# Blocked softmax and triangular solve: leaf transposes split into four tasks, the inverse transposed ahead of the gather, three buffers of exponentials, the shift turned one unit later

### Which function is being tuned?

```python
logits = jnp.einsum('bhqd,bhkd->bhqk', q, k) * scale
probs = jax.nn.softmax(logits + causal_mask, axis=-1)
L = jnp.eye(s, dtype=probs.dtype) - jnp.tril(probs, -1)
rhs = jnp.diagonal(probs, axis1=-2, axis2=-1)[..., None] * v
A = jax.scipy.linalg.solve_triangular(L, rhs, lower=True)
attn_output = A.transpose(0, 2, 1, 3).reshape(b, s, HID)
return attn_output @ Wd.T + bd
```

### Which lines change?

The four leaf transposes of a block become four tasks, one after each second unit of the plan. The inverse is transposed ahead of the gather and not behind the first right side; the weighting of the values becomes a task of its own at the start of the chain and writes straight into `rhs`, so that `rhs_v` goes. The exponentials `probs` get a third buffer. `turn_shift` of block p + 2 comes one unit later. Half of the first block of queries is loaded on ScalarE's DMA queue, and each load issues its six parts of one batch, then those of the other.

```diff
-        units += ahead[:1] + [Task("turn_shift", p)] + ahead[1:4] + own(p) + ahead[4:5] + [Task("leaves", p)]
+        units += ahead[:1] + [Task("turn_shift", p)] + ahead[1:4] + own(p) + ahead[4:5]
+        units += [Task("leaves", p, 0), Task("leaves", p, 1), Task("leaves", p, 2), Task("leaves", p, 3)]
...
-            return units + [Task("log", p + 2)] + last[:2] + [Task("turn_shift", p + 2)] + last[2:]
+            return units + [Task("log", p + 2)] + last[:3] + [Task("turn_shift", p + 2)] + last[3:]
...
     def chain(p):
-        first = [Task("gather", p), Task("turn_u", p)] if p % TPB else [Task("start", p)]
-        rest = [Task("inverse", p), Task("leaf", p, 0)]
+        if p % TPB:
+            events = [Task("weigh", p), Task("inverse", p), Task("gather", p), Task("turn_u", p), Task("leaf", p, 0)]
+        else:
+            events = [Task("weigh", p), Task("inverse", p), Task("leaf", p, 0)]
         for q in range(3):
-            rest += [Task("partial", p, q), Task("leaf", p, q + 1)]
-        return first + rest
+            events += [Task("partial", p, q), Task("leaf", p, q + 1)]
+        return events
...
-        n, begun = len(units), len(events) - 8
-        at = [3, 5] if begun == 2 else [3]
-        at += [6, 6] + [6 + (n - 6) * k // 6 for k in range(1, 7)]
-        if n < 12:
+        n = len(units)
+        at = [1, 2, 3, 5, 6] if p % TPB else [3, 6, 6]
+        at += [6 + (n - 6) * k // 6 for k in range(1, 7)]
+        if n < 15:
             at = [0] * len(events)
...
-            if m == 7 and n >= 12 and p % TPB < TPB - 1:
-                plan.append(Task("leaves", p + 1))
+            if m in (7, 9, 11, 13) and n >= 15 and p % TPB < TPB - 1:
+                plan.append(Task("leaves", p + 1, (m - 7) // 2))
...
-        probs = sb("probs", [P, 2, SEQ])
+        probs = sb("probs", [P, 3, SEQ])
...
-        own_prob = sb("own_prob", [P, HEADS2])
+        own_prob = sb("own_prob", [P, 2, HEADS2])
...
+                def weigh_values(p):
                     dve.wait_ge(m["own_grown"], p + 1)
+                    at_least(dve, m["rows_done"], 4 * p)
...
-                def take_leaves(p):
+                    weights = own_prob[:, p % 2].unsqueeze(2).broadcast_to([P, HEADS2, HD])
+                    dve.tensor_tensor(rhs[:], v, weights, ALU.mult
+                                      ).then_inc(m["v_weighted" if p % NB else "rhs_ready"], 1)
+
+                def take_leaves(p, q):
+                    r = rows_of(q)
...
+                            last = dve.tensor_tensor(rhs[:, h], u, rhs[:, h], ALU.add)
...
             def _(act):
+                load_q(act, 0, 1)
...
-                    at_least(act, m["multiplied"], PAST[t] - 2)
-                    act.activation(probs[:, PAST[t] % 2], room(t), ACT.Exp).then_inc(m["expd"], 1)
+                    at_least(act, m["multiplied"], PAST[t] - 3)
+                    act.activation(probs[:, PAST[t] % 3], room(t), ACT.Exp).then_inc(m["expd"], 1)
```

More of the change, by code:

```diff
@@ L1054, in softmax_and_solve @@
         outer = sb("outer", [P, 256])
-        rhs_v = sb("rhs_v", [P, 2, HEADS2, HD])
         u_T = sb("u_T", [P, 8, P])
@@ L1123, in slot_of, with load_q @@
             return ps_p[c * LEAF:c * LEAF + HD, GROUP[p, g] % SLOTS, :]
+        src = k_source(parts)
+        def load_q(eng, p, b2):
+            half, i = p // NB, p % NB
+            for n in range(NSLOT):
+                eng.dma_start(q_blk[n * HD:(n + 1) * HD, p % 3, b2 * NH:(b2 + 1) * NH, :],
+                              src[SLOTS_Q[n], 0, half * 2 + b2][:, :, i * P:(i + 1) * P]
+                              ).then_inc(q_loaded[p % 3], 16)
         with nc.Block() as blk:
@@ L1127, in _ @@
             def _(sp):
[L1128 to L1136, removed]
                 def shift_rows(p):
@@ L1142, in shift_rows @@
                                      shift_parts[:, s]).then_inc(m["shift_in"], 16)
-                for p in range(3):
-                    load_q(p)
+                load_q(sp, 0, 0)
+                for p in (1, 2):
+                    for b2 in range(2):
+                        load_q(sp, p, b2)
                 shift_rows(0)
@@ L1150, in _ @@
                         sp.wait_ge(m["scored"], LAST["any", p])
-                        load_q(p + 3)
+                        for b2 in range(2):
+                            load_q(sp, p + 3, b2)
                     if p % NB + 2 < NB:
@@ L1170, in _ @@
                     pool.wait_ge(m["eye_step"], 2 * p + 2)
-                    pool.wait_ge(m["leaves_in"], p + 1)
+                    pool.wait_ge(m["leaves_in"], 4 * (p + 1))
                     for k in range(LEAF - 1):
@@ L1215, in split_shift @@
                                       ).then_inc(m["parts_ready"], 1)
+                def weigh_values(p):
                     dve.wait_ge(m["own_grown"], p + 1)
+                    at_least(dve, m["rows_done"], 4 * p)
                     v = a_half(p).rearrange("p (h d) -> p h d", d=HD)
-                    dve.tensor_tensor(rhs_v[:, p % 2], v, own_prob[:].unsqueeze(2).broadcast_to([P, HEADS2, HD]),
-                                      ALU.mult).then_inc(m["v_weighted"], 1)
-                def take_leaves(p):
+                    weights = own_prob[:, p % 2].unsqueeze(2).broadcast_to([P, HEADS2, HD])
[3 more added lines that the diff above has]
+                    r = rows_of(q)
                     dve.wait_ge(m["expd"], LAST["own", p])
                     at_least(dve, m["leaf_step"], p * STEPS)
[L1224 to L1228, removed]
+                    dve.transpose(leaf[r].rearrange("p i j -> p (i j)"),
+                                  own_T[p % 2][r, :, r].rearrange("p h i -> p i h")).then_inc(m["leaves_in"], 1)
                 def take_inverse(p):
@@ L1254, in first_side @@
                 def first_side(p):
[L1255 to L1265, removed]
+                    dve.wait_ge(m["v_weighted"], gathers(p))
+                    dve.wait_ge(m["u_turned"], gathers(p))
+                    for x in range(2):
+                        h = slice(x * NH, (x + 1) * NH)
+                        u = room(Task("gather", p))[:, 512 * x:512 * (x + 1)].rearrange(
+                            "p (h w) -> p h w", w=LEAF)[:, :, 0:HD]
+                        last = dve.tensor_tensor(rhs[:, h], u, rhs[:, h], ALU.add)
                     last.then_inc(m["rhs_ready"], 1)
@@ L1294, in _ @@
                     elif t.kind == "leaves":
-                        take_leaves(t.p)
+                        take_leaves(t.p, t.a)
                     elif t.kind == "inverse":
@@ L1301, in _ @@
                         add_past(t)
-                    elif t.kind in ("turn_u", "start"):
+                    elif t.kind == "weigh":
+                        weigh_values(t.p)
+                    elif t.kind == "turn_u":
                         first_side(t.p)
@@ L1328, in own_probability @@
                     act.wait_ge(m["own_logged"], p + 1)
-                    at_least(act, m["v_weighted"], p)
-                    act.activation(own_prob[:], own_log[:], ACT.Exp).then_inc(m["own_grown"], 1)
+                    at_least(act, m["rows_done"], 4 * (p - 2) + 1)
+                    act.activation(own_prob[:, p % 2], own_log[:], ACT.Exp).then_inc(m["own_grown"], 1)
                 def own(t):
@@ L1335, in own @@
                     if t.p > 1:
-                        act.wait_ge(m["leaves_in"], t.p - 1)
+                        act.wait_ge(m["leaves_in"], 4 * (t.p - 1))
                     act.activation(own_T[t.p % 2][:, 8 * t.a:8 * t.a + 8, :].rearrange("p h q -> p (h q)"), room(t),
@@ L1428, in products @@
                             mm = pe.matmul(slot_of(t.p, h0 + x), a_of(t.p, j0 + y, h0 + x),
-                                           probs[:, PAST[past] % 2, at:at + P],
+                                           probs[:, PAST[past] % 3, at:at + P],
                                            start=(j0 + y == 0 and (h0 + x) % 8 < 4),
```

### Where does the old version spend its time?

How to read it: one execution, slowest core, us unless ns; L and a number is a source line. 1 busy time by engine, 2 the same in 40 slices (tenths; PEclk the granted TensorE clock), 3 DMA queues, 4 the chain that set the end, 5 groups by cost and what they waited for, 6 DMA issues and landing times. The chain is left out here.

```text
span 2719.3 us, 51138 instructions
## 1 busy us (share of the span) xinstructions
PE 2134.6 (78%) x20792; PEld 1389.7 (51%) x20792; DVE 1413.2 (52%) x2978; ACT 1017.1 (37%) x1954; POOL 861.3 (32%) x1440
## 2 busy tenths in 40 slices
PE   6998789995644367887875467788887699999996
PEld 4666545553423245554544344554466466666664
DVE  5777633324545376667642476666744433333332
ACT  2222111111212446667754456667762122222220
POOL 2444401113322455434431556434432200000000
PEclk9999989997877555666776556666777799999998
DMA  2000010002276200010136110000002200000001
GB/s 85 2 1 1 1 35 0 0 0 105 68 111 104 20 14 14 14 14 2 14 50 69 14 14 14 14 14 2 2 3 69 74 0 1 0 0 0 0 0 62
DMA packets 92505, 68.59 MB, mean 25 GB/s; under 512 B 56483, under 2 KB 83619, under 8 KB 92163
## 3 DMA queue, kind: packets, MB, share of 16 engines
q1 hardware_dynamic: 88736, 59.08, 11.0%
q10 hardware_dynamic: 3555, 6.49, 1.7%
HBM read 43.99 MB, written 20.97 MB: 24 GB/s over the span
## 5 line engine op out<-in xcount | busy, mean ns | idle before, releaser
L1318 ACT ACTIVATE att_ps_s<-att_ps_s,att_neg_max 128x256 f32<-128x256 f32 (+7 forms) x512 | 365.8, 720 | 251.1 <-DVE att_neg_max L1189 250.6
L1387 PE MATMUL att_ps_s<-k_all,att_q_blk 96*128 96x512 bf16 (+3 forms) x768 | 302.3, 493 | 109.2 <-ACT att_ps_s L1318 86.2
L1189 DVE TENSOR_REDUCE att_neg_max<-att_ps_s 128x1 f32<-128x640 f32 (+7 forms) x352 | 346.1, 1026 | 60.0 <-PE att_ps_s L1390 57.5
L1175 POOL TENSOR_TENSOR att_outer<-att_leaf,att_inverse 128x31 f32<-128x31 f32 (+15 forms) x496 | 252.5, 509 | 280.0 <-DVE att_leaf L1226 242.3
L1179 POOL TENSOR_TENSOR att_inverse<-att_inverse,att_outer 128x31 f32<-128x31 f32 (+15 forms) x496 | 268.2, 541 | 38.9
L1841 PE MATMUL moe_ps_y<-moe_w,moe_hT 128*128 128x256 f32 x1152 | 262.1, 381 | 3.1 <-DVE moe_hT L1728 3.1
L1739 DVE SCALAR_TENSOR_TENSOR moe_acc<-moe_ps_y,moe_comb,moe_acc 128x256 f32<-128x256 f32 x256 | 106.2, 477 | 288.4 <-PE moe_ps_y L1841 288.4
L1841 PEld LDWEIGHTS moe_ps_y<-moe_w,moe_hT 128*128 128x128 f32 x1152 | 219.3, 191 | 64.7 <-issue 32.5
L1825 PE MATMUL moe_ps_h<-moe_xT,moe_w 128*128 128x512 f32 x512 | 233.0, 598 | 0.0
L1343 ACT ACTIVATE att_probs<-att_ps_s 128x1024 f32<-128x1024 f32 x168 | 170.9, 1026 | 147.0 <-PE att_ps_p L1428 86.8
L1415 PE MATMUL att_ps_s<-att_q_blk,k_all 99*128 99x128 bf16 x1792 | 176.5, 263 | 36.8 <-issue 11.9
(11 more groups left out here) (216 smaller groups left out, 3604.1 us busy)
## 6 DMA issues: line engine op xcount, KB each, us to landing
qk_parts<-rot_stage SPq DMA_DIRECT2D x8, 1536.0 KB, 5.9
att_q_blk<-qk_parts SPq DMA_DIRECT2D x192, 64.0 KB, 4.0
k_all<-qk_parts ACTq DMA_DIRECT2D x24, 256.0 KB, 22.6
k_all<-qk_parts SPq DMA_DIRECT2D x24, 256.0 KB, 11.4
x_rest<-x_sb SPq DMA_DIRECT2D x1, 4096.0 KB, 18.5
x_sb<-x_rest SPq DMA_DIRECT2D x8, 512.0 KB, 4.5
moe_w<-in_L_ffn_w SPq DMA_DIRECT2D x16, 256.0 KB, 5.0
out_x<-x_sb SPq DMA_DIRECT2D x4, 1024.0 KB, 8.4
```

The source lines that it names most:

```text
L1175: pool.tensor_tensor(t, leaf[:, k + 1:LEAF, k].unsqueeze(2).broadcast_to([P, below, w]), inverse[:, k, 0:w].unsqueeze(1).broadcast_to([P, ...
L1189: dve.tensor_reduce(neg_max[:, t.p % 2, t.a:t.a + n], room(t).rearrange("p (n w) -> p n w", n=n)[:, :, 0:W], AX, ALU.max, negate=True).the ...
L1318: last = act.activation(out, out, ACT.Exp, bias=neg_max[:, t.p % 2, h:h + 1], accum_out=total[:, t.p % 2, h:h + 1])
L1387: mm = pe.matmul(out[:, c:c + w], q_blk[0:KROWS, p % 3, h, :], k_all[0:KROWS, h, c:c + w], start=True, stop=not own)
```

### How long did it take before?

| | us |
|---|---|
| median of 3 runs (2712.91 to 2724.31) | 2716.16 |
| profiled execution | 2721.11 |
| its span | 2719.3 |
| 1050 to 1200 us: TensorE, VectorE, ScalarE, GpSimd busy | 119.38, 100.33, 96.37, 70.43 |
| 900 to 1050 us: the same | 81.54, 89.63, 77.50, 97.23 |
| granted TensorE clock, mean of the run | 0.799 |
| granted clock, 1050 to 1200 us | 0.61 |

### What was predicted before the run?

The solve was taken to be bound by hand-overs between engines following one plan, none of them full. Terms 33 + 12 + 8 + 4 - 9 = 48 us gave 2668 us, range 2638 to 2698 us.

### Faster or slower?

Change in run time: +0.37%.

The median is 2725.48 us (2717.93 to 2738.03, 20 runs) against 2716.68 us before (2710.30 to 2724.31, 20 runs). The ratio is 1.0037, 95% interval 1.0025 to 1.0048: slower by a little over a third of a per cent. The profiled execution after took 2736.22 us (span 2734.4), 10.7 us above its median, that of before 2721.11 us, so the two traces differ by 15.1 us where the medians differ by 8.8.

A forecast was written before the change was run, and what follows sets the result against it.

The forecast's parts named there:

- GpSimd's later start: In three or four blocks without slack, last leaf lands later, VectorE waits for the inverse ahead of gather's sum: 9 us lost.
- The inverse ahead of the gather: In a dozen blocks the transpose waits about 1.1 us behind the first right side; moving it ahead gives some 12 us.
- The leaf transposes as four tasks: In the solve, TensorE's ten waits behind the block of leaf transposes, 40.3 us, should nearly go: 33 us gained.
- The later shift: Shift turned one unit later in the solve meets part of its 57.4 us of waits: 8 us gained.
- the queries on two queues: Loading the first queries on two queues takes perhaps 4 us of their 22.0 us wait.
- The strongest way to be slower: GpSimd's inverse late in most blocks, VectorE stands ahead of the gather, each losing a few microseconds net: about 2735 us; slower 0.05.

### Why was the prediction wrong?

The forecast was 2668 us, 48 us less than before; the kernel took 2725.48 us, 9 us more.

**The main cause.** In five of the sixteen row blocks (1, 2, 9, 10 and 15: the first two behind the start of each half of the batch, and the last of all) the change makes GpSimd's inversion of the leaves set the time, and it puts more work into that chain at both ends. The four leaf transposes, spread over six units of the plan, reach GpSimd later; the sum behind the gather, now queued on VectorE behind the inverse, comes after GpSimd and no longer beside it. In the two traces these five blocks went from 275.4 to 320.6 us, +45.2 us; with the leaves at one place and the inverse behind the gather again they took 276.6 us. In medians, with the four transposes at one place again in blocks 1, 2 and 7 of each half alone, and nothing else undone, the kernel took 2704.03 us, 21 us less than the change and 0.6% less than before; with the transposed inverse alone put back behind the gather it took 2715.62 us, 10 us less than the change. So the spread won in the long blocks about what it lost in the early ones and the last (24.5 against 21.4 us), and the 9 us by which the kernel came out slower are the size of the new order's 10 us.

**The step that failed.** The prediction counted 9 us lost by GpSimd's later start "in the three or four blocks without slack, the last one above all". In the traces the loss was 45.2 us, five times that, and the place was wrong too: the last block lost 7.8 us, the four early ones 37.4. For blocks 1 and 9 the sign was in the trace of before: VectorE waited for GpSimd four times, and of these 37.1 us two waits, 17.68 and 16.94 us, lie in blocks 0 and 8, and two, 1.23 and 1.26 us, in blocks 1 and 9. A wait of 1.2 us looks small, but it says that GpSimd is the last to finish there. In block 1 GpSimd's first step then came 8.4 us later behind the leaf solve of block 0 (21.25 us instead of 12.89) and its own leaf solve 4.6 us later behind the inverse, and the block grew by those 13.0 us. In blocks 2, 10 and 15 no such wait showed, but the inverse had been ready only 8.3, 6.2 and 1.7 us ahead of its transpose. Blocks 3 to 6 and 11 to 14 do have slack (before the change GpSimd stood idle 21 to 41 us there until its inverse had been taken), and together they became 17.1 us shorter.

**The inverse ahead of the gather, counted as a gain of 12 us.** It was a loss. The wait of about 1.1 us in each of a dozen blocks did go, but with the leaves at one place the five blocks took 11.1 us more for the new order (287.7 against 276.6), with the leaves spread 25.2 us (320.6 against 295.4), and the long blocks changed with it by 2 us at most. With the inverse put back behind the turned sums, the leaves still spread, the kernel took 2715.62 us, 10 us less than the change. In block 1 VectorE waited 18.25 us for the inverse while the gather's result had lain ready for it since about 994.8 us, and copied it at 1008.34. The Trainium skill, PSUM — Partial Sum Buffer, section Engine vs sequencer instructions, says that the queues of ScalarE, VectorE and GpSimd are strict first in, first out. By that rule a wait placed early in VectorE's queue holds what stands behind it; the trace agrees with those 13.5 us.

**The leaf transposes as four tasks, counted as 33 us.** The mechanism was right. TensorE's wait for the copied partial sums, 40.3 us before, shrank to 5.0 us, and comparing traces of kernels that differ in this alone, blocks 3 to 6 and 11 to 14 with block 7 became 24 to 28 us shorter (640.8 + 86.3 against 659.3 + 92.1; 639.9 + 83.4 against 661.3 + 90.3). In medians, spreading the leaves of blocks 3 to 6 and 11 to 14 alone took 24.5 us off (2728.53 to 2704.03). As a gain of those blocks it was somewhat too large a term; spread in all blocks, the transposes gained 3 us, no more than the noise.

**The later shift, counted as 8 us, and the queries on two queues, 4 us.** Neither showed. With only these, the third buffer and the separate weighting left of the change, the kernel stood at 1.0005 of before (0.9986 to 1.0024). The turned shift did wait 10 us less (47.7 against 57.4), but the products waited 9 us longer for exponentials (18.9 against 10.3); that the one wait turned into the other was not shown apart. The first queries were waited for 22.0 us before and 22.4 after, and between 20.2 and 22.2 us in the four other kernels with the load on two queues: at most 2 us came of it.

**The strongest way to be slower** was named rightly, GpSimd late and VectorE standing ahead of the gather, but "in most blocks", for 2735 us. It took five blocks for 2725.48 us, with the gain of the long blocks still there. A time slower by over 0.5% was given a chance of 0.05; what came, 0.37% slower, falls into the 0.11 for within 0.5%.

### What carries over to other kernels?

Where one engine waits even a microsecond for another in each pass, ask whether that other engine sets the time there: look at the wait of each block by itself, not at the sum, and ask at the shortest block first what a later start costs. Splitting a long task helps the engines that wait behind it and delays whoever needs its last part; here it paid only where that consumer had time to spare. In a queue that is worked off in order, a wait for a late producer belongs behind the work that doesn't need it.

### What did the runs show of the hardware?

In the long blocks the pauses for the copies shrank by 35.3 us, TensorE's idle time by less, and its busy time grew. Windows over blocks 3 to 6 and 11 to 14, before (start and end, us, busy time of PE, PEld, DVE, ACT, POOL with counts, granted clock of TensorE, share and GB/s of the DMA):

```profile
1062.03:1390.96 328.93, 270.44 (x4164) 161.58 (x4164) 216.70 (x337) 224.80 (x361) 133.57 (x256) 0.65 0.08 12
1670.36:1998.44 328.08, 264.99 (x4164) 159.01 (x4164) 216.64 (x336) 224.51 (x361) 133.63 (x256) 0.67 0.05 7
```

And after:

```profile
1077.18:1398.59 321.41, 272.50 (x4164) 162.48 (x4164) 216.49 (x337) 224.67 (x360) 133.46 (x256) 0.63 0.06 12
1687.09:2006.33 319.24, 269.26 (x4164) 160.69 (x4164) 216.55 (x336) 224.64 (x360) 133.48 (x256) 0.65 0.03 7
```

For the same 8328 matmuls TensorE was busy 541.8 us instead of 535.4, at a granted clock of 0.63 and 0.65 of full speed instead of 0.65 and 0.67, though it stood idle 22.7 us less (98.9 against 121.6). The other traces show that this does not follow the pauses. With the leaves spread and the inverse put back TensorE was busy 535.5 us in the same blocks (granted clock 0.66 and 0.65), with the leaves at one place and the pauses back 543.9 us (0.64 and 0.66), with both put back 540.2 us (0.66 and 0.66), and with the leaves spread only in the long blocks 541.2 us (0.65 and 0.64). So some 8 us of TensorE's time in these blocks differ from trace to trace whether the pauses are there or not, and what sets them stays open.

The leaf transposes on VectorE, 32 partitions of 1024 elements each, took 1.94 us on average after the change, and the transpose of the inverse, 128 partitions of 1024, took 1.24 us. The narrower one reads its source in strides; whether that is the reason was not tried.
